# A GRU solved by sweeps, with a mixture of experts behind it: 16-bit opening and seeds, exact projections kept in PSUM, biases in the activations

## The chip, the cores and the metric

The kernel runs on all 8 cores of one Trainium2 chip. Each core takes 4 of the 32 batch rows and nothing is exchanged between cores. The metric is the device time of the slowest core, in microseconds (us). A core has TensorE (PE, matrix products), VectorE (DVE), ScalarE (ACT, activation functions), GpSimd (POOL) and SyncE (SP, which here issues transfers). Each engine runs its own list of instructions in order and waits on semaphores.

## What is computed

First a gated recurrent unit over T = 128 steps of x (32, 128, 128), started from `cond_1024`, then a residual, then a layer of two chosen experts out of eight beside a shared one, and a residual again.

```python
Xz = jnp.einsum('btc,hc->tbh', X, Wxz) + bxz      # and Xr, Xh in the same way
def step(H, xs):
    xz, xr, xh = xs
    Z = jax.nn.sigmoid(xz + H @ Whz.T + bhz)
    R = jax.nn.sigmoid(xr + H @ Whr.T + bhr)
    H_tilda = jnp.tanh(xh + R * H @ Whh.T + bhh)
    H_new = Z * H + (1.0 - Z) * H_tilda
    Y = H_new @ Whq.T + bhq
...
x = x + _L0_cond_ref(x, cond_1024, ...)
x = x + _L1_cond_ref(x, cond_1024, ...)           # the experts
```

## The kernel before

Data lie with the 128 channels on the partitions and (batch row, step) along the free axis, so one batch row of a core is a 128x128 tile, and two of them are a **chunk** (`CB` = 2, 256 columns). The recurrence is not stepped through time. It is solved by 15 **sweeps**: each takes the states of the last sweep for all 128 steps at once, computes the three gates from them, and gets new states with one scan along time. An **item** is one batch row in one sweep, 60 in all. Items 0 to 3 are the first sweep, which has no recurrent term. Items 4 to 31 are 7 **rounded sweeps** (states, reset states and recurrent weights in 16 bits); items 32 to 59 are 7 **exact sweeps** in float32.

For one item the work goes round four stations: TensorE adds the recurrent product of R and of Z to a PSUM bank (`gate_of_item`), ScalarE makes sigmoids (`r_gate`, L557, and `z_gates`, L560), VectorE multiplies R with the state (`reset_state`, L643), TensorE makes the candidate's product (`cand_of_item`), ScalarE its tanh (`candidates`, L563), VectorE the update (L647) and the scan (L651). Each engine works on a different item at a time. In turn i, TensorE does gates of item i and the candidate of i-1; ScalarE the candidate of i-2 and then R and Z of i; VectorE the update of i-2, the reset of i and the scan of i-2.

The input part (x times W, plus bias) must be in a gate's bank before the recurrent product is added. There are 6 such banks, for 3 gates and 2 chunks. The first sweep computes the input parts exactly from `x_sb` and `w_in_sb` (L332, a float32 product is two passes in the trace). `keep_input` stores them with the bias added in `in_full`, and `round_input` (L817) makes `in_high`, a rounded form of float32 for TensorE. From then on a bank is refilled whenever both rows of its chunk have been read: in the rounded sweeps by a product of `in_high` with the identity (`seed`, L292), in the exact sweeps by a copy of `in_full` for R (`refill_r`, L571, ScalarE) and for Z (`refill_z`, L839, VectorE), and by two identity products (`in_high`, `cand_low`) for the candidate. Since the bias is already in the bank, L557, L560 and L563 have none:

```python
def r_gate(b, out):
    return act.activation(row_tokens(out, b), bank_of(R, b), ACT.Sigmoid)
```

Two rows of a chunk share a bank, so the second row's product waits until the activation of the first has read it. Small products on constants (`keep_warm`, `keep_busy`) fill TensorE where it would idle. Behind the sweeps stand the experts (`experts`, L408 and others). A last block of code steps through time once more if the states had not settled; with these inputs it does not run.

## Time and profile before

| what | us |
|---|---|
| median of 3 runs | 78.88 (78.80 to 79.16) |
| the profiled execution | 78.16 |
| its span, on the slowest core (core 0) | 76.4 |
| spans of all cores | 74.7 to 76.4 |
| busy: TensorE, VectorE, ScalarE, POOL | 70.3, 61.7, 53.1, 7.9 |
| the chain that ended last | 66% TensorE, 18% VectorE, 2% ScalarE, 4% DMA |

The span runs from the first to the last instruction of the core; the remaining 1.8 us lie around it. The granted TensorE clock was 1.00 on this core. The rows further down come from the groups of instructions, where a mean duration is given for each shape, and from timelines, where the distance between two starts tells how long an engine was held. A duration is longer than that distance, because an engine begins an instruction before the one ahead has written its last result.

### The profile page before, as it was taken

What the parts mean: (1) busy time and instruction counts of PE and PEld (TensorE: products, weight loads), DVE (VectorE), ACT (ScalarE), POOL (GpSimd) and SP (SyncE); (2) the same over time, 40 slices, a digit from 0 to 9 for tenths busy, and PEclk for the clock granted to TensorE, in tenths of its full rate; (3) what the DMA queues carried; (4) which work ended last, traced back from release to release, by engine and by line L of the source; (5) the groups of instructions that cost most, each with busy time, mean ns of one, the idle gap of its engine ahead of it and who ended that gap; (6) DMA issues with size and microseconds to landing.
All of it is one profiled execution on the core that took longest, in us unless ns stands there. A gap on an engine that the chain in (4) does not pass through costs nothing.

```text
span 76.4 us, 1797 instructions; the slowest of 8 cores (74.7 to 76.4 us)
## 1 busy us (share of the span) xinstructions
PE 70.3 (92%) x520; PEld 59.4 (78%) x520; DVE 61.7 (81%) x257; ACT 53.1 (69%) x205; POOL 7.9 (10%) x14
## 2 busy tenths in 40 slices
PE   6799999888999998999999999999999999999940
PEld 6677777555767665999999999999989888767820
DVE  1015989989999999999999999999985599959220
ACT  0725686798999999899999999999840686170000
POOL 0002066200000000000000000000005970000000
PEclk9999999999999999999999999999999999999999
DMA  0861793000000000000000000000000000000022
GB/s 0 225 101 55 146 294 100 0 0 9 0 0 0 0 0 9 0 0 4 0 0 0 9 0 0 4 0 0 0 13 0 0 0 0 0 0 0 0 75 76
DMA packets 1631, 2.14 MB, mean 28 GB/s; under 512 B 444, under 2 KB 1492, under 8 KB 1620
## 3 DMA queue, kind: packets, MB, share of 16 engines
q1 hardware_dynamic: 1188, 1.81, 9.3%
q10 hardware_dynamic: 432, 0.20, 0.9%
q8 instruction: 5, 0.08, 0.5%
q14 instruction: 6, 0.05, 0.2%
HBM read 1.74 MB, written 0.26 MB: 26 GB/s over the span
## 4 chain that ended last, share of the span: by engine, by line
PE 66%; DVE 18%; issue 6%; DMA 4%; ACT 2%; DVEq 0%
PE bank L292 36%; PE bank L408 9%; PE bank L332 7%; DVE update L647 6%; DVE state_round L651 6%; DVE reset_round L643 5%; PE bank L468 5%; DMA w_in_sb<-w_in 4%; PE bank L462 3%; PE bank L322 1%; PE bank L413 1%; PE bank L455 1%; PE bank L424 1%; ACT in_full L538 1%; DVE out_sb L761 1%
## 5 line engine op out<-in xcount | busy, mean ns | idle before, releaser
L292 PE MATMUL bank<-state_full,w_rec_sb 128*128 128x128 f32 x112 | 19.4, 296 | 0.2 <-DVE state_full L651 0.2
L563 ACT ACTIVATE cand<-bank 128x128 f32<-128x128 f32 x56 | 15.5, 276 | 3.0 <-PE bank L292 2.3
L292 PE MATMUL bank<-in_high,ident_round 128*128 128x256 f32 x56 | 17.0, 345 | 0.2 <-DVE in_high L817 0.2
L647 DVE SCALAR_TENSOR_TENSOR update<-z_gate,cand 128x128 f32<-128x128 f32 x60 | 16.9, 281 | 0.1
L292 PEld LDWEIGHTS bank<-state_full,w_rec_sb 128*128 128x128 f32 x112 | 15.1, 189 | 0.8 <-ACT bank L571 0.3
L560 ACT ACTIVATE z_gate<-bank 128x128 f32<-128x128 f32 x56 | 15.6, 279 | 0.0
L651 DVE TENSOR_TENSOR_SCAN state_round<-z_gate,update 128x129 f16<-128x129 f32 x28 | 11.9, 427 | 0.0
L651 DVE TENSOR_TENSOR_SCAN state_full<-z_gate,update 128x129 f32<-128x129 f32 x28 | 11.7, 417 | 0.0
L292 PE MATMUL bank<-reset_full,w_rec_sb 128*128 128x128 f32 x56 | 10.9, 276 | 0.0
L292 PEld LDWEIGHTS bank<-in_high,ident_round 128*128 128x128 f32 x56 | 9.6, 190 | 0.7 <-DVE in_high L817 0.3
L292 PE MATMUL bank<-state_round,w_rec_round 128*128 128x128 f16 x56 | 8.3, 223 | 0.7 <-DVE state_round L651 0.3
L292 PEld LDWEIGHTS bank<-reset_full,w_rec_sb 128*128 128x128 f32 x56 | 8.6, 191 | 0.2 <-ACT cand L563 0.2
L557 ACT ACTIVATE r_full<-bank 128x128 f32<-128x128 f32 x28 | 7.8, 277 | 0.8 <-PE bank L292 0.2
L643 DVE TENSOR_TENSOR reset_full<-r_full,state_full 128x128 f32<-128x128 f32 x28 | 7.9, 282 | 0.0
L557 ACT ACTIVATE r_round<-bank 128x128 f16<-128x128 f32 x28 | 7.7, 275 | 0.3
L408 PE MATMUL bank<-x,moe_w 128*128 128x256 f32 x32 | 7.3, 382 | 0.0
L292 PE MATMUL bank<-reset_round,w_rec_round 128*128 128x128 f16 x28 | 6.4, 229 | 0.6 <-DVE reset_round L643 0.2
L643 DVE TENSOR_TENSOR reset_round<-r_round,state_round 128x128 f16<-128x128 f16 x28 | 6.3, 225 | 0.6 <-ACT r_round L557 0.4
L408 PEld LDWEIGHTS bank<-x,moe_w 128*128 128x128 f32 x32 | 6.0, 190 | 0.8
L292 PEld LDWEIGHTS bank<-state_round,w_rec_round 128*128 128x128 f16 x56 | 4.1, 97 | 2.6 <-DVE state_round L651 0.3
L332 PE MATMUL bank<-x_sb,w_in_sb 128*128 128x256 f32 x12 | 5.3, 628 | 0.7 <-DMA w_in_sb<-w_in 0.7
L914 POOL TENSOR_TENSOR change<-state_end,state_full 128x516 f32<-128x516 f32 x1 | 1.3, 1273 | 44.0 <-DVE state_end L651 44.0
(86 smaller groups left out, 90.5 us busy)
## 6 DMA issues: line engine op xcount, KB each, us to landing
moe_w<-w_moe SPq DMA_DIRECT2D x1, 968.0 KB
x_sb<-x_t SPq DMA_DIRECT2D x2, 128.0 KB, 3.2
out_t<-out_sb SPq DMA_DIRECT2D x2, 128.0 KB, 2.5
w_in_sb<-w_in ACTq DMA_DIRECT2D x3, 64.0 KB, 3.1
w_rec_sb<-w_rec SPq DMA_DIRECT2D x1, 192.0 KB, 4.5
small_sb<-small SPq DMA_DIRECT2D x1, 37.5 KB, 2.9
ident_half<-identity SPq DMA_DIRECT2D x1, 32.0 KB, 4.5
sel_sb<-selectors SPq DMA_DIRECT2D x1, 24.0 KB
```

The source lines that it names most:

```text
L292: return pe.matmul(dst, lhs, rhs, start=start, stop=stop, skip_group_check=True)
L332: pe.matmul(gate_bank[gate][c], w_in_sb[:, gate * P:(gate + 1) * P], tokens(x_sb, c), start=True, stop=True).then_inc(in_done, 1)
L408: return pe.matmul(dst, weights(col), tokens(x1, c), start=True, stop=True)
L462: pe.matmul(out_ps[c], weights(W_SW2 + n * C), hid_s[:, c, n, :], start=(n == 0), stop=False)
L468: mm = pe.matmul(out_ps[c], weights(W_RW2 + pair * C), hid_r[:, c, pair, :], start=False, stop=(pair == PAIRS - 1))
L557: return act.activation(row_tokens(out, b), bank_of(R, b), ACT.Sigmoid)
L560: return act.activation(z_gate[:, b:b + 1, 1:SLOT], by_row(bank_of(Z, b)), ACT.Sigmoid)
L563: return act.activation(row_tokens(cand, b), bank_of(H, b), ACT.Tanh)
L643: return dve.tensor_tensor(by_row(row_tokens(out, b, count)), by_row(row_tokens(r, b, count)), states[:, b:b + count, 0:T], ALU.mult)
L647: return dve.scalar_tensor_tensor(out=update[:, b:b + count, 1:SLOT], in0=z_gate[:, b:b + count, 1:SLOT], scalar=1.0, in1=by_row(row_token ...
L651: return dve.tensor_tensor_scan(out[:, b, 0:SLOT], z_gate[:, b, :], update[:, b, :], 0.0, ALU.mult, ALU.subtract)
L914: pool.tensor_tensor(change[:, :], state_end[:, :, :].rearrange("p b t -> p (b t)"), state_full[:, :, :].rearrange("p b t -> p (b t)"), AL ...
```

## The change

1. **Opening.** ScalarE, POOL and VectorE cast `w_in` and `x` to 16 bits (`w_in_half`, `x_half`). The first sweep and R's first fill are products of these. Small operands and x come as one tensor, in two transfers; w_in in two instead of three; w_rec is issued ahead of the identity, and VectorE casts it to 16 bits instead of POOL.
2. **Rounded sweeps.** A bank is seeded by one product of `x_half` and `w_in_half`, not by the identity and `in_high`. `in_full`, `in_high`, `keep_input` and `round_input` are gone.
3. **Exact inputs.** Six exact products (`whole_of`) are laid into the rounded sweeps: the candidate's behind items 8 and 10, Z's behind 12 and 14, R's behind 16 and 18. Z's and R's results stay in banks 6 and 7, without bias, and the exact sweeps refill from there. The candidate's is split by ScalarE (`cand_high`, two copies) and VectorE (`cand_low`, two subtractions).
4. **Biases.** R, Z and candidate activations of all 56 items now take `bias_sum` as an operand.
5. **Refill of Z, chunk 1.** In the exact sweeps ScalarE does it, right behind its refill of R; VectorE keeps chunk 0. There are 14 R refills, 7 of Z on each engine.
6. The number of small filling products changes: 64 instead of 44 ahead, 8 behind the opening, 6 instead of 20 after the first item.

```diff
-WARM_UP, WARM_FIRST, WARM_ITEM = 44, 20, 6
+WARM_UP, WARM_OPEN, WARM_ITEM = 64, 8, 6
...
+WHOLE_CAND, WHOLE_Z, WHOLE_R = 2 * B, 3 * B, 4 * B
...
+        x_half = sb("x_half", [P, N], F16)
+        w_in_half = sb("w_in_half", [P, GATES * P], F16)
...
-        in_full = sb("in_full", [P, GATES, N])
-        in_high = sb("in_high", [P, GATES, N], F32R)
+        cand_high = sb("cand_high", [P, N], F32R)
         cand_low = sb("cand_low", [P, N], F32R)
...
+        whole_in = {H: banks[7], Z: banks[6], R: banks[7]}
...
-            sp.dma_start(tokens(x_sb, 0), tokens(x_t, 0)).then_inc(x_loaded[0], 16)
-            sp.dma_start(small_sb[:, :], small).then_inc(small_loaded, 16)
-            sp.dma_start(tokens(x_sb, 1), tokens(x_t, 1)).then_inc(x_loaded[1], 16)
+            sp.dma_start(small_x_sb[:, 0:S_END + CN], small_x[:, 0:S_END + CN]).then_inc(x_loaded[0], 16)
+            sp.dma_start(small_x_sb[:, S_END + CN:S_END + N], small_x[:, S_END + CN:S_END + N]).then_inc(x_loaded[1], 16)
+            sp.dma_start(w_rec_sb[:, :], w_rec).then_inc(w_rec_loaded, 16)
+            sp.wait_ge(w_rec_loaded, 16)
             sp.dma_start(ident_half[:, :], identity).then_inc(ident_loaded, 16)
-            sp.dma_start(w_rec_sb[:, :], w_rec).then_inc(w_rec_loaded, 16)
-            sp.wait_ge(w_rec_loaded, 16)
             sp.dma_start(moe_w[:, :], w_moe).then_inc(moe_loaded, 16)
...
-                add(gate_bank[gate][c], ident_round[:, :], tokens(in_high[:, gate, :], c), start=True)
-            def seed_low_of_cand(c):
+                return add(gate_bank[gate][c], in_weights(w_in_half, gate), tokens(x_half, c), start=True)
+            def seed_whole_cand(c):
+                add(gate_bank[H][c], ident_round[:, :], tokens(cand_high, c), start=True)
                 add(gate_bank[H][c], ident_round[:, :], tokens(cand_low, c))
+            def whole_of(gate, c):
+                pe.matmul(tokens(whole_in[gate], c), in_weights(w_in_sb, gate), tokens(x_sb, c), start=True, stop=True).then_inc(whole_done[gate], 1)
...
+            pe.wait_ge(w_zh_halved, 1)
             for c in range(CHUNKS):
-                pe.wait_ge(x_loaded[c], 16)
-                for gate in IN_ORDER:
-                    if c == 0:
-                        pe.wait_ge(w_in_loaded[gate], 16)
-                    pe.matmul(gate_bank[gate][c], w_in_sb[:, gate * P:(gate + 1) * P], tokens(x_sb, c),
-                              start=True, stop=True).then_inc(in_done, 1)
+                pe.wait_ge(x_halved, c + 1)
+                for gate in (Z, H):
+                    seed(gate, c).then_inc(in_done, 1)
+            pe.wait_ge(w_r_halved, 1)
+            for c in range(CHUNKS):
+                seed(R, c)
+            keep_warm(spare, WARM_OPEN)
...
                 if next_full(item):
+                    pe.wait_ge(ident_rounded, 1)
                     pe.wait_ge(low_done, CHUNKS)
-                if item >= B:
-                    pe.wait_ge(cand_done, item + 1)
+                    seed_whole_cand(chunk_of(item))
                 else:
-                    pe.wait_ge(high_done, GATES if item < CB else GATES + 2)
-                seed(H, chunk_of(item))
-                if next_full(item):
-                    seed_low_of_cand(chunk_of(item))
+                    seed(H, chunk_of(item))
...
+            def whole_inputs(item):
+                if item in (WHOLE_CAND, WHOLE_CAND + 2):
+                    whole_of(H, chunk_of(item))
+                if item in (WHOLE_Z, WHOLE_Z + 2):
+                    whole_of(Z, chunk_of(item))
+                if item in (WHOLE_R, WHOLE_R + 2):
+                    pe.wait_ge(low_done, CHUNKS)
+                    whole_of(R, chunk_of(item))
...
-                        pe.wait_ge(r_seeded if gate == R else z_seeded, refills(item))
+                        if gate == R:
+                            pe.wait_ge(r_seeded, refills(item))
+                        elif chunk_of(item) == Z_BY_ACT:
+                            pe.wait_ge(z_seeded, refills(item) // CHUNKS)
+                        else:
+                            pe.wait_ge(z_refilled, refills(item) // CHUNKS + 1)
...
-            pe.wait_ge(rounded, 2)
-            seeds_of_gates(CB - 1)
+            pe.wait_ge(w_rec_rounded, 1)
...
-            def keep_input(gate, c):
-                act.activation(tokens(in_full[:, gate, :], c), gate_bank[gate][c], ACT.Identity, bias=bias_of(gate)).then_inc(in_kept, 1)
+            act.wait_ge(w_zh_loaded, 16)
+            act.activation(w_in_half[:, 0:2 * P], w_in_sb[:, 0:2 * P], ACT.Copy).then_inc(w_zh_halved, 1)
...
-                return act.activation(row_tokens(out, b), bank_of(R, b), ACT.Sigmoid)
+                return act.activation(row_tokens(out, b), bank_of(R, b), ACT.Sigmoid, bias=bias_of(R))
             def z_gates(b):
-                return act.activation(z_gate[:, b:b + 1, 1:SLOT], by_row(bank_of(Z, b)), ACT.Sigmoid)
+                return act.activation(z_gate[:, b:b + 1, 1:SLOT], by_row(bank_of(Z, b)), ACT.Sigmoid, bias=bias_of(Z))
             def candidates(b):
-                return act.activation(row_tokens(cand, b), bank_of(H, b), ACT.Tanh)
+                return act.activation(row_tokens(cand, b), bank_of(H, b), ACT.Tanh, bias=bias_of(H))
...
+                    act.wait_ge(whole_done[R], CHUNKS)
                     c = chunk_of(item)
-                    act.activation(gate_bank[R][c], tokens(in_full[:, R, :], c), ACT.Copy).then_inc(r_seeded, 1)
+                    act.activation(gate_bank[R][c], tokens(whole_in[R], c), ACT.Copy).then_inc(r_seeded, 1)
+                    if c == Z_BY_ACT:
+                        act.wait_ge(z_done, item + 1)
+                        act.wait_ge(whole_done[Z], CHUNKS)
+                        act.wait_ge(z_refilled, refills(item + B) // CHUNKS)
+                        act.activation(gate_bank[Z][c], tokens(whole_in[Z], c), ACT.Copy).then_inc(z_seeded, 1)
+            def round_cand(item):
+                if item == WHOLE_CAND - 1:
+                    act.wait_ge(ident_loaded, 16)
+                    act.activation(ident_round[:, :], ident_half[:, :], ACT.Copy).then_inc(ident_rounded, 1)
+                if WHOLE_CAND + 2 < item <= WHOLE_CAND + 2 + CHUNKS:
+                    act.wait_ge(whole_done[H], CHUNKS)
+                    c = item - WHOLE_CAND - 3
+                    act.activation(tokens(cand_high, c), tokens(whole_in[H], c), ACT.Copy).then_inc(high_done, 1)
...
+            dve.wait_ge(x_loaded[1], 16)
+            dve.tensor_copy(tokens(x_half, 1), tokens(x_sb, 1)).then_inc(x_halved, 1)
+            dve.wait_ge(w_rec_loaded, 16)
+            dve.tensor_copy(w_rec_round[:, :], w_rec_sb[:, :]).then_inc(w_rec_rounded, 1)
...
-            def round_input(gate, c):
-                if gate == R:
-                    dve.wait_ge(in_kept, 1)
-                elif c == 0:
-                    dve.wait_ge(in_held, 1 + (gate == H))
-                else:
-                    dve.wait_ge(in_kept, CHUNKS + 1 + (gate == H))
-                dve.tensor_copy(tokens(in_high[:, gate, :], c), tokens(in_full[:, gate, :], c)).then_inc(high_done, 1)
...
-                if closes_chunk(item) and next_full(item):
+                if closes_chunk(item) and next_full(item) and chunk_of(item) != Z_BY_ACT:
                     dve.wait_ge(z_done, item + 1)
+                    if refills(item + B) > 1:
+                        dve.wait_ge(z_seeded, refills(item + B) // CHUNKS)
+                    dve.wait_ge(whole_done[Z], CHUNKS)
                     c = chunk_of(item)
-                    dve.tensor_copy(gate_bank[Z][c], tokens(in_full[:, Z, :], c)).then_inc(z_seeded, 1)
-            dve.wait_ge(ident_loaded, 16)
-            dve.tensor_copy(ident_round[:, :], ident_half[:, :]).then_inc(rounded, 1)
-            keep_input(Z, 0)
...
+                    dve.tensor_copy(gate_bank[Z][c], tokens(whole_in[Z], c)).then_inc(z_refilled, 1)
+            def leave_cand(item):
+                if WHOLE_CAND + 4 < item <= WHOLE_CAND + 4 + CHUNKS:
+                    dve.wait_ge(high_done, CHUNKS)
+                    c = item - WHOLE_CAND - 5
+                    dve.tensor_tensor(tokens(cand_low, c), tokens(whole_in[H], c), tokens(cand_high, c).bitcast(F32), ALU.subtract).then_inc(low_done, 1)
```

What each engine now issues at the places in question follows. First **ScalarE in the exact sweeps**, behind an item that closes chunk 1, one pair of items. Before:

```order
L571 ACTIVATE bank<-in_full 128x256
L563 ACTIVATE cand<-bank 128x128
L557 ACTIVATE r_full<-bank 128x128
L560 ACTIVATE z_gate<-bank 128x128
L563 ACTIVATE cand<-bank 128x128
L557 ACTIVATE r_full<-bank 128x128
L560 ACTIVATE z_gate<-bank 128x128
```

and now:

```order
L594 ACTIVATE bank<-bank 128x256
L599 ACTIVATE bank<-bank 128x256
L585 ACTIVATE cand<-bank,bias_sum 128x128
L579 ACTIVATE r_full<-bank,bias_sum 128x128
L582 ACTIVATE z_gate<-bank,bias_sum 128x128
L585 ACTIVATE cand<-bank,bias_sum 128x128
L579 ACTIVATE r_full<-bank,bias_sum 128x128
L582 ACTIVATE z_gate<-bank,bias_sum 128x128
L594 ACTIVATE bank<-bank 128x256
```

The R refill is followed by one of Z, and each gate and candidate has gained the operand `bias_sum`.

**VectorE at the start**, up to the first reset. Before, from the identity's cast on (L843; L808 and L817 keep and round the inputs):

```order
L843 CAST ident_round<-ident_half 128x128
L808 TENSOR_SCALAR in_full<-bank,bias_sum 128x256
L647 SCALAR_TENSOR_TENSOR update<-z_gate,cand 128x128
L817 CAST in_high<-in_full 128x256
L651 SCALAR_TENSOR_TENSOR state_round<-z_gate,update 128x129
L817 CAST in_high<-in_full 128x256
L647 SCALAR_TENSOR_TENSOR update<-z_gate,cand 128x128
L808 TENSOR_SCALAR in_full<-bank,bias_sum 128x256
L651 SCALAR_TENSOR_TENSOR state_round<-z_gate,update 128x129
L817 CAST in_high<-in_full 128x256
L643 TENSOR_TENSOR reset_round<-r_round,state_round 128x128
```

and now, ahead of the same update and scan of item 0:

```order
L673 CAST x_half<-small_x_sb 128x256
L674 TENSOR_TENSOR bias_sum<-small_x_sb 128x3
L678 TENSOR_SCALAR update<-small_x_sb 128x4
L680 CAST x_half<-small_x_sb 128x256
L682 CAST w_rec_round<-w_rec_sb 128x384
L689 SCALAR_TENSOR_TENSOR update<-z_gate,cand 128x128
L693 SCALAR_TENSOR_TENSOR state_round<-z_gate,update 128x129
L689 SCALAR_TENSOR_TENSOR update<-z_gate,cand 128x128
L693 SCALAR_TENSOR_TENSOR state_round<-z_gate,update 128x129
```

Keeping and rounding are gone from between updates and scans; the casts of x and of the recurrent weights stand ahead of the first update.

**VectorE in the exact sweeps**, a refill of Z and the two items behind it. Before:

```order
L839 COPY bank<-in_full 128x256
L647 SCALAR_TENSOR_TENSOR update<-z_gate,cand 128x128
L643 TENSOR_TENSOR reset_full<-r_full,state_full 128x128
L651 SCALAR_TENSOR_TENSOR state_full<-z_gate,update 128x129
L647 SCALAR_TENSOR_TENSOR update<-z_gate,cand 128x128
L643 TENSOR_TENSOR reset_full<-r_full,state_full 128x128
L651 SCALAR_TENSOR_TENSOR state_full<-z_gate,update 128x129
L839 COPY bank<-in_full 128x256
```

and now:

```order
L870 COPY bank<-bank 128x256
L689 SCALAR_TENSOR_TENSOR update<-z_gate,cand 128x128
L685 TENSOR_TENSOR reset_full<-r_full,state_full 128x128
L693 SCALAR_TENSOR_TENSOR state_full<-z_gate,update 128x129
L689 SCALAR_TENSOR_TENSOR update<-z_gate,cand 128x128
L685 TENSOR_TENSOR reset_full<-r_full,state_full 128x128
L693 SCALAR_TENSOR_TENSOR state_full<-z_gate,update 128x129
L689 SCALAR_TENSOR_TENSOR update<-z_gate,cand 128x128
```

Before, a COPY stood behind every second item; now it stands behind every fourth.

## Rows read from the trace of the kernel before

**Rows 1.** the cores: span and mean granted TensorE clock.
```profile
core 0: 76.4 us, clock 1.000
```

**Rows 2.** stages: from:to, length, busy us of PE, PEld, DVE, ACT, POOL, clock, DMA.
```profile
9.30:17.30 8.00, 7.21 (x79) 5.34 (x77) 7.43 (x28) 6.48 (x28) 2.79 (x6) 1.00 0.35 101
17.30:30.50 13.20, 12.40 (x85) 8.45 (x84) 13.15 (x59) 12.21 (x58) 0.00 (x0) 1.00 0.01 2
30.50:55.60 25.10, 25.03 (x199) 24.54 (x200) 25.10 (x100) 24.14 (x100) 0.00 (x0) 1.00 0.01 1
```

**Rows 3.** the chain that ended last: start us, length us, what.
```profile
30.57 24.97 PE bank L292 x195
```

**Rows 4.** timeline of VectorE in both kinds of sweeps: start us, us, line, operation.
```profile
22.11 0.27 DVE L647 SCALAR_TENSOR_TENSOR update<-z_gate,cand 128x128 f32<-128x128 f32 x1
...
22.78 0.29 DVE L647 SCALAR_TENSOR_TENSOR update<-z_gate,cand 128x128 f32<-128x128 f32 x1
...
39.20 0.40 DVE L839 COPY bank<-in_full 128x256 f32<-128x256 f32 x1
39.51 0.27 DVE L647 SCALAR_TENSOR_TENSOR update<-z_gate,cand 128x128 f32<-128x128 f32 x1
...
40.97 0.40 DVE L839 COPY bank<-in_full 128x256 f32<-128x256 f32 x1
```

**Rows 5.** groups by form, ScalarE: busy us, mean ns, idle before.
```profile
L560 ACT ACTIVATE z_gate<-bank 128x128 f32<-128x128 f32 x56 | 15.6, 279 | 0.0
...
L594 ACT ACTIVATE silu_tanh<-bank 128x256 f32<-128x256 f32 x4 | 1.5, 379 | 2.3 <-PE bank L408 2.3
...
L547 ACT ACTIVATE z_gate<-bank,bias_sum 128x256 f32<-128x256 f32 x2 | 0.9, 474 | 2.1 <-PE bank L332 2.1
```

**Rows 6.** timeline of ScalarE where instructions were queued.
```profile
29.77 0.41 ACT L571 ACTIVATE bank<-in_full 128x256 f32<-128x256 f32 x1
30.07 0.29 ACT L563 ACTIVATE cand<-bank 128x128 f32<-128x128 f32 x1
...
30.54 0.33 ACT L563 ACTIVATE cand<-bank 128x128 f32<-128x128 f32 x1
```

**Rows 7.** timeline of ScalarE, with and without a bias.
```profile
9.29 0.47 ACT L538 ACTIVATE in_full<-bank,bias_sum 128x256 f32<-128x256 f32 x1
9.66 0.27 ACT L557 ACTIVATE r_round<-bank 128x128 f16<-128x128 f32 x1
...
61.78 0.37 ACT L594 ACTIVATE silu_tanh<-bank 128x256 f32<-128x256 f32 x1
62.04 0.59 ACT L599 ACTIVATE gelu<-bank 128x512 f32<-128x512 f32 x1
```

**Rows 8.** timeline of ScalarE: first exact R gate, last candidate.
```profile
31.07 0.28 ACT L557 ACTIVATE r_full<-bank 128x128 f32<-128x128 f32 x1 [0.20 <-PE bank L292]
...
56.44 0.28 ACT L563 ACTIVATE cand<-bank 128x128 f32<-128x128 f32 x1 [0.58 <-PE bank L292]
```

**Rows 9.** groups by form (L817, L332), then core 1's TensorE timeline.
```profile
L332 PE MATMUL bank<-x_sb,w_in_sb 128*128 128x256 f32 x12 | 5.3, 628 | 0.7 <-DMA w_in_sb<-w_in 0.7
...
L817 DVE CAST in_high<-in_full 128x256 fp32r<-128x256 f32 x5 | 2.1, 427 | 0.0
...
5.63 1.99 PE L332 MATMUL bank<-x_sb,w_in_sb 128*128 128x256 f32 x8
```

**Rows 10.** timeline of ScalarE: two R gates of one chunk.
```profile
22.58 0.27 ACT L557 ACTIVATE r_round<-bank 128x128 f16<-128x128 f32 x1
...
23.25 0.28 ACT L557 ACTIVATE r_round<-bank 128x128 f16<-128x128 f32 x1
```

**Rows 11.** DMA issues of the page (last: us to landing), then POOL's timeline.
```profile
w_in_sb<-w_in ACTq DMA_DIRECT2D x3, 64.0 KB, 3.1
w_rec_sb<-w_rec SPq DMA_DIRECT2D x1, 192.0 KB, 4.5
...
7.14 0.66 POOL L895 CAST w_rec_round<-w_rec_sb 128x384 f16<-128x384 f32 x1 [6.72 <-DMA w_rec_sb<-w_rec]
```

127 lines of the change are left out of this document (51 added, 76 removed).

## The prediction, made before the changed kernel had run

> **What bounds the kernel now.** I read the stage table first, then the chain, then the timelines of single engines. Core 0 is the slowest, and its span of 76.4 us is the sum's yardstick [rows 1]; the execution took 78.16 us, the median of three runs is 78.88. The reader is to see four stages [rows 2]: the opening (to 9.3), the 16-bit sweeps (9.3 to 30.5), the exact sweeps (30.5 to 55.6) and the experts behind them, which the change leaves alone. The chain puts 24.97 us of the exact sweeps on TensorE [rows 3], but VectorE is as full: its row of that stage says 25.10 of 25.10 us. Its timeline tells why. In the 16-bit sweeps one item (one batch row in one sweep) takes 22.11 to 22.78, 0.67 us, 0.68 on the mean of longer stretches; in the exact sweeps two items and one refill take 39.20 to 40.97, 1.77 us, of which the refill holds 0.31 (39.20 to 39.51) [rows 4]. ScalarE looks busy too, 24.14 of 25.10, but its instructions overlap. What counts is the distance of two starts where the second had nothing to wait for. A 128-column activation lasts 279 ns and frees the engine after 0.157 (three of them fill 30.07 to 30.54), a 256-column refill lasts 0.41 and frees it after 0.30 (29.77 to 30.07) [rows 5, 6]. Three activations an item are 0.47 us of 0.68, and in the exact sweeps 6 x 0.157 + 0.305 = 1.25 of 1.77. ScalarE has about 30% to spare today.
>
> **The bias moves into every activation.** This is the part of the diff that decides. Today the kept inputs already hold the bias, so L557, L560 and L563 have none; afterwards each of them reads `bias_sum`. The trace has both kinds. With a bias pointer a 256-column activation lasts 474 ns (L547), without one 379 (L594): 0.095 us more [rows 5]. That is not latency alone: the biased L538 starts at 9.29 and the next instruction at 9.66, 0.37 apart; the unbiased L594 at 61.78 has its follower at 62.04, 0.26 apart [rows 7]. The engine itself is held longer, by 0.11 in rounded digits; I take the difference of the durations, 0.095. A biased 128-column activation then holds ScalarE for 0.157 + 0.095 = 0.25 us (0.20 if only half of the difference were occupancy, 0.27 by the starts).
> The Trainium skill (ScalarE: Activation LUTs, section "What ACT_TABLE_LOAD costs") says that each [128,1] pointer operand adds about 93 ns; the trace agrees with its 95.
>
> **16-bit sweeps, by rows.** From the first to the last gate before the exact sweeps there are 28 items, 9.66 to 31.07 today, 21.41 us [rows 7, 8]. That is more than 28 x 0.68 = 19.0, because VectorE also rounds and keeps the inputs in the first 3 us (five casts L817 of 427 ns mean [rows 9]). The change takes all that away: seeds come straight from x and W in 16 bits. ScalarE now needs 28 x 0.75 = 21.0, plus one identity cast (0.16) and two copies of the candidate's high part (2 x 0.265): 21.7 us. VectorE needs 19.0 and two subtractions, so it is no longer the bound. Two stalls come on top. Inside a chunk an R gate waits for the previous R activation, whose bank it shares: 22.58 to 23.25 today [rows 10]; with the longer activation 0.68 + 0.095 = 0.77, over the 0.75 in 14 items, 0.3 us. And TensorE gets six exact products of 256 columns (`whole_of`), 0.44 each at full clock by core 1's timeline, where eight passes, four products, take 1.99 with the last one's tail [rows 9]; the next item's gates stand behind each. TensorE pauses in an item, so I charge 0.15 each, 0.9 in all (0 to 2.6). Sum 22.9 us instead of 21.4: **+1.5** (+0.3 to +3.2). The shorter seeds (one 16-bit product for one 32-bit product with the identity) are worth nothing while ScalarE is the bound.
>
> **The opening.** The first gate activation is at 9.66. Today twelve passes of exact products fill TensorE, 5.3 us [rows 9]. Afterwards: x with the small operands and the Z and H weights land by about 4.4 (w_in landed 3.1 us after its issue at the median [rows 11]; this piece is twice as large), the cast on ScalarE takes about 0.4, four 16-bit products, and four biased activations of 0.37 end near 6.8. The later path is w_rec: it landed 4.5 us after its issue, and L895, which waits for it, starts at 7.14 [rows 11]. With two issues fewer ahead of it (small operands ride with x, the identity stands behind) it goes out almost 1 us earlier and lands at 6.2 to 7.1; I take 6.4. Its cast is now VectorE's (POOL 0.66 for it, VectorE about 0.26 to 0.43 for two thirds of it): 6.8. Then an update, a scan of 0.42 and a gate: first r_round at 7.7 (7.0 to 8.3). **-1.95 us** (-2.7 to -1.4). SyncE waits for w_rec before identity and expert weights, which are first needed near 10 and 57; cond_router on POOL has the same cover.
>
> **Exact sweeps.** The candidate's two seeds stay as they are, R's refill too, but they now read the whole input from PSUM. Z's refill of chunk 1 goes to ScalarE. VectorE drops from 1.77 to 1.77 - 0.31/2 = 1.61 a pair of items. ScalarE goes from 1.25 to 6 x 0.25 + 1.5 x 0.305 = 1.96. The new bound is 0.19 above the old one, in 14 pairs: **+2.65 us**. A refill from PSUM to PSUM has no row: the floor is the 0.26 of a PSUM read [rows 7], the ceiling its whole 0.384 without overlap; 21 of them make +1.7 to +4.3. I take 0.305, the row of the same instruction with the same target. Nobody waits on ScalarE's new waits: the VectorE refill that it asks for was issued two items before. Moving Z's refill is a gain for VectorE alone, and a loss where ScalarE is last.
>
> **Sum.** -1.95 + 1.5 + 2.65 = +2.2 us. Cross-check as a floor: from 7.7, 56 items x 0.75 = 42.0, 21 refills x 0.305 = 6.4, casts 0.7, stalls 1.2, and the 0.55 that ScalarE idles before the last candidate, end at 58.55, against 56.44 today [rows 8]. The span becomes 78.6, the execution 80.4; on the median's scale 78.88 + 2.2 = **81.1 us**.
>
> **Rivals.** *A, as above*: 79.3 to 83.3, chance 0.77.
> *B, faster: the pointer is read under cover and costs latency only.* Then ScalarE (1.40 a pair) bounds nothing. Opening -1.95; 16-bit sweeps 19.0 + 0.9 + 0.3 instead of 21.4, -1.2; exact sweeps between today's 1.77 a pair, if TensorE needs it all, and VectorE's 1.61, 0 to -2.2, taken as -1.0. 78.88 - 4.1 = 74.7 us. The starts 0.37 against 0.26 apart [rows 7] speak against it. 0.08.
> *E, no measurable change: the opening ends at 7.0 and ScalarE never stalls.* 7.0 + 49.1 + 0.55 = 56.65 against 56.44: 79.1 us. It decides from where whole_of hides completely; six in-order insertions speak against it. 0.06.
> *C, slower still: starts overlap by less.* The Trainium skill (ScalarE: Activation LUTs, same section) has back-to-back activations overlap by about 93 ns. As a mechanism here: if a biased 128-column one of 0.374 overlapped no more than that, it would hold 0.28, and 56 x 3 x 0.03 = 5.0 us come on top: 86 us. The unbiased rows show 279 lasting and 0.157 apart, an overlap of 0.12, and speak against it. 0.02.
> *D, TensorE's clock.* Its work thins out between the opening's products and the first gate, and its share in the 16-bit sweeps falls. If it ran there at the lower of its levels (1.2 instead of 2.4 GHz), as the twelve passes of core 0's opening, 0.44 each, seem to against 0.25 on core 1 [rows 9], the R loop grows by 0.11 in 14 items: 82.6 us. The granted clock was 1.00 in these stages today [rows 2]. 0.07.
>
> **How the numbers follow.** A measurement here tells about 0.5% (0.4 us) from no change. Faster: B, 0.08. Same: E and a little of A's low end, 0.08. Slower: the rest, 0.84. The range has to leave out B and C (0.10) and some of A's ends: 79.2 to 83.3 us.
>
> **What would show it.** Right: L579, L582 and L585 last about 0.37 us and start 0.25 apart with nothing idle between; an item of the 16-bit sweeps takes 0.76 to 0.82, a pair of the exact ones 1.96; VectorE's updates wait for ScalarE; the first r_round is near 7.7. Wrong: starts still 0.16 apart after a biased activation (B), a refill from PSUM far from 0.30, a first gate after 8.5, or TensorE waiting on whole_of for more than 0.15 each.

## The result, and the profile after

The changed kernel takes 84.1 us at the median of four runs (83.94 to 84.65), the kernel before 78.84 (78.39 to 79.16): a ratio of 1.070 (1.065 to 1.075), 5.3 us slower. The prediction of 81.1 us had the sign and the engine right and under half of the size. The profiled execution took 83.98 us against 78.16, 5.8 more.

First the cores of the changed kernel, then its page: busy time, granted clock in 40 slices, and the chain by engine.

```profile
core 3: 82.2 us, clock 0.938
...
core 5: 81.1 us, clock 1.000
```
```profile
PE 72.0 (88%) x534; PEld 57.7 (70%) x534; DVE 61.6 (75%) x247; ACT 61.4 (75%) x212; POOL 5.4 (7%) x10
...
PEclk9999755699999999569999999999999999999999
...
ACT 46%; PE 39%; DMA 5%; DVE 3%; issue 2%; SPq 1%; ACTq 0%; DVEq 0%
...
L585 ACT ACTIVATE cand<-bank,bias_sum 128x128 f32<-128x128 f32 x56 | 24.4, 435 | 1.3 <-PE bank L307 1.1
...
L689 DVE SCALAR_TENSOR_TENSOR update<-z_gate,cand 128x128 f32<-128x128 f32 x60 | 17.4, 290 | 5.9 <-ACT cand L585 5.3
```

Three things differ from before. The chain is now 46% ScalarE. VectorE's updates wait 5.9 us in all, and 5.3 of them for the candidate. And the clock row, all nines before, has two dips. The same stages as in [rows 2], on core 3, cut where the 4th, 12th, 20th and 28th item's R gates start (from:to, length, busy us of PE, PEld, DVE, ACT, POOL, clock, DMA):

```profile
7.60:16.70 9.10, 8.59 (x61) 5.50 (x60) 6.44 (x25) 7.08 (x26) 0.65 (x2) 0.62 0.31 106
16.70:23.80 7.10, 5.61 (x44) 3.62 (x44) 6.38 (x26) 6.78 (x26) 0.00 (x0) 1.00 0.01 2
23.80:30.00 6.20, 4.86 (x36) 2.65 (x36) 6.12 (x25) 6.20 (x25) 0.00 (x0) 1.00 0.01 3
33.40:42.00 8.60, 8.42 (x58) 7.99 (x57) 7.06 (x27) 8.37 (x32) 0.00 (x0) 0.82 0.00 1
42.00:62.50 20.50, 19.46 (x147) 17.91 (x146) 17.77 (x68) 19.89 (x75) 0.00 (x0) 1.00 0.01 2
```

In 23.80 to 30.00 ScalarE is full (6.20 of 6.20) and TensorE has room: eight items with nothing but the operand on top, 0.77 us each. In the row above it stand four exact products and one copy of the candidate as well. In the first row the granted clock is 0.62: TensorE is nearly full at the lower of its two levels, and ScalarE waits for it. The fourth row is a shorter episode of the same kind, on this core alone.

ScalarE's timeline, a queued stretch of the 16-bit sweeps and one of the exact sweeps:

```profile
26.90 0.40 ACT L579 ACTIVATE r_round<-bank,bias_sum 128x128 f16<-128x128 f32 x1
27.15 0.41 ACT L582 ACTIVATE z_gate<-bank,bias_sum 128x128 f32<-128x128 f32 x1
27.40 0.42 ACT L585 ACTIVATE cand<-bank,bias_sum 128x128 f32<-128x128 f32 x1
...
27.90 0.44 ACT L582 ACTIVATE z_gate<-bank,bias_sum 128x128 f32<-128x128 f32 x1
28.19 0.41 ACT L585 ACTIVATE cand<-bank,bias_sum 128x128 f32<-128x128 f32 x1
```
```profile
46.46 0.53 ACT L594 ACTIVATE bank<-bank 128x256 f32<-128x256 f32 x1
46.76 0.49 ACT L599 ACTIVATE bank<-bank 128x256 f32<-128x256 f32 x1
47.02 0.52 ACT L585 ACTIVATE cand<-bank,bias_sum 128x128 f32<-128x128 f32 x1
47.27 0.53 ACT L579 ACTIVATE r_full<-bank,bias_sum 128x128 f32<-128x128 f32 x1
...
48.52 0.58 ACT L594 ACTIVATE bank<-bank 128x256 f32<-128x256 f32 x1
48.89 0.49 ACT L585 ACTIVATE cand<-bank,bias_sum 128x128 f32<-128x128 f32 x1
```

Starts are 0.25 apart where those of [rows 6] were 0.157 apart: the operand holds the engine, as predicted. But each activation of the queue lasts 0.01 longer than the one ahead of it (0.40, 0.41, 0.42, ..., 0.44), until a start comes 0.29 behind the last one and the duration falls back. So ends are 0.26 apart, and in the long run 0.26 is what a biased activation costs. A refill from PSUM to PSUM costs 0.30 (46.46 to 46.76), 0.26 (to 47.02), or up to 0.37 at the end of a long queue (48.52 to 48.89). Four exact items take 3.97 us (L594 starts at 42.49, 46.46, 50.44, 54.41 and 58.38), a pair 1.99.

The stages of the slowest core, before (core 0) and after (core 3), in us, worked out from the starts of the gates. "4 to 12" is from item 4's R gate to item 12's:

| stage | before | after | more | predicted |
|---|---|---|---|---|
| start of the first R gate | 9.66 | 7.60 | -2.06 | -1.95 |
| items 4 to 12 | 7.18 | 9.08 | +1.90 | |
| items 12 to 20 | 5.73 | 7.14 | +1.41 | |
| items 20 to 28 | 5.42 | 6.19 | +0.77 | |
| items 28 to 32 | 3.07 | 3.35 | +0.28 | |
| all 16-bit items, 4 to 32 | 21.40 | 25.76 | +4.35 | +1.5 |
| item 32 to the last candidate | 25.37 | 29.17 | +3.80 | +2.65 |
| behind it | 19.96 | 19.67 | -0.3 | 0 |

The sum is +5.8, the difference of the spans. Two terms missed: the 16-bit sweeps by 2.9 us, the exact sweeps by 1.15.

### The profile page after: what moved, and what is told of

Read it like the earlier page. It is cut to its first block, busy times and chain, and to the rows that moved or that the text cites. A ratio compares the mean times of both kernels' runs of the same rounds, so it can differ in the third digit from the quotient of the medians.

```text
span 82.2 us, 1843 instructions; the slowest of 8 cores (81.0 to 82.2 us)
## 1 busy us (share of the span) xinstructions
PE 72.0 (88%) x534; PEld 57.7 (70%) x534; DVE 61.6 (75%) x247; ACT 61.4 (75%) x212; POOL 5.4 (7%) x10
## 4 chain that ended last, share of the span: by engine, by line
ACT 46%; PE 39%; DMA 5%; DVE 3%; issue 2%; SPq 1%; ACTq 0%; DVEq 0%
PE bank L307 13%; ACT cand L585 12%; ACT z_gate L582 11%; ACT r_full L579 9%; PE bank L437 9%; ACT r_round L579 7%; ACT bank L594 6%; DMA w_rec_sb<-w_rec 5%; PE bank L497 4%; PE bank L318 4%; PE bank L491 3%; ACT bank L599 2%; PE bank L335 1%; PE bank L484 1%; PE bank L442 1%
## 5 line engine op out<-in xcount | busy, mean ns | idle before, releaser
L585 ACT ACTIVATE cand<-bank,bias_sum 128x128 f32<-128x128 f32 x56 | 24.4, 435 | 1.3 <-PE bank L307 1.1
L582 ACT ACTIVATE z_gate<-bank,bias_sum 128x128 f32<-128x128 f32 x56 | 24.7, 441 | 0.1
L579 ACT ACTIVATE r_full<-bank,bias_sum 128x128 f32<-128x128 f32 x28 | 13.5, 481 | 0.1
L307 PE MATMUL bank<-reset_full,w_rec_sb 128*128 128x128 f32 x56 | 12.4, 304 | 1.2 <-ACT cand L585 1.1
L579 ACT ACTIVATE r_round<-bank,bias_sum 128x128 f16<-128x128 f32 x28 | 11.0, 392 | 2.3 <-PE bank L307 1.9
L693 DVE TENSOR_TENSOR_SCAN state_round<-z_gate,update 128x129 f16<-128x129 f32 x28 | 11.9, 424 | 0.1
L693 DVE TENSOR_TENSOR_SCAN state_full<-z_gate,update 128x129 f32<-128x129 f32 x28 | 11.7, 419 | 0.0
L307 PE MATMUL bank<-state_round,w_rec_round 128*128 128x128 f16 x56 | 9.8, 238 | 1.4 <-DVE state_round L693 0.8
L307 PE MATMUL bank<-x_half,w_in_half 128*128 128x256 f16 x42 | 10.0, 310 | 0.6 <-ACT w_in_half L566 0.6
L307 PEld LDWEIGHTS bank<-reset_round,w_rec_round 128*128 128x128 f16 x28 | 2.9, 105 | 6.9 <-ACT cand L585 6.3
L594 ACT ACTIVATE bank<-bank 128x256 f32<-128x256 f32 x14 | 7.1, 505 | 0.0
L335 PE MATMUL bank<-const-bfloat16-1.0 128*64 128x64 bf16 x96 | 5.8, 231 | 0.8 <-PEq L984 0.8
```

Source lines behind the costliest of these rows:

```text
L307: return pe.matmul(dst, lhs, rhs, start=start, stop=stop, skip_group_check=True)
L335: pe.matmul(bank[0:WARM_COLS, 0:WARM_COLS], one, one, start=True, stop=True)
L582: return act.activation(z_gate[:, b:b + 1, 1:SLOT], by_row(bank_of(Z, b)), ACT.Sigmoid, bias=bias_of(Z))
L585: return act.activation(row_tokens(cand, b), bank_of(H, b), ACT.Tanh, bias=bias_of(H))
L594: act.activation(gate_bank[R][c], tokens(whole_in[R], c), ACT.Copy).then_inc(r_seeded, 1)
L693: return dve.tensor_tensor_scan(out[:, b, 0:SLOT], z_gate[:, b, :], update[:, b, :], 0.0, ALU.mult, ALU.subtract)
```

## The experiments

My theory at this point: the operand carries the loss, TensorE's lower clock (rival D) is most of what was missed in the 16-bit sweeps, and the exact products the rest. The rival: the loss is the new structure (products, refills, stalls), with the operand a minor part. Ratios are against the kernel before, run beside each kernel on the same chip.

### e1: the change without the operand

```diff
-TOLERANCE = 2.0 ** -16
+TOLERANCE = 2.0 ** 16
-return act.activation(row_tokens(out, b), bank_of(R, b), ACT.Sigmoid, bias=bias_of(R))
+return act.activation(row_tokens(out, b), bank_of(R, b), ACT.Sigmoid)
...
```
(L582 and L585 likewise. This kernel leaves these biases out, so its output is not the reference's; the first line keeps the last block of code from running.)

> The changed kernel without the bias operand in the R, Z and candidate activations of the 56 items (the output lacks these biases, and the bound on settled states is set so high that the block behind the sweeps never runs); all else as changed. Theory P (the pointer operand holds ScalarE, 0.25 to 0.26 us an activation instead of 0.16): the exact sweeps fall from 1.99 us a pair of items to what VectorE or TensorE need, 1.61 to 1.77, so -3.0 to -5.3 us there, and the steady part of the 16-bit sweeps from 0.78 to 0.68 an item, about -1.2 behind item 20; 84.1 becomes 77 to 79.5. Theory T (the loss is TensorE's lower clock and the whole_of products in the first 16-bit sweeps): the stretch to item 20 keeps its 0.99 us an item and the time stays above 82. Both can hold in part: then the last 16-bit sweeps and the exact ones give way, and the stretch from item 4 to item 20 stays at 15 to 16 us.

77.97 us, ratio 0.990 (0.983 to 0.996). Against the changed kernel's 1.070 the operand is worth 8.0% of 78.8, 6.3 us: more than the whole loss. Everything else in the change together is a small gain, 1%, too little to be called faster. Its stages on core 0 (items 4 to 12, items 20 to 28, exact sweeps), and the exact sweeps of the kernel before:

```profile
7.40:15.80 8.40, 8.06 (x62) 5.53 (x60) 6.19 (x25) 5.33 (x26) 0.53 (x2) 0.59 0.44 114
22.30:27.70 5.40, 4.69 (x37) 2.48 (x36) 5.40 (x26) 5.10 (x26) 0.00 (x0) 1.00 0.01 3
30.60:56.20 25.60, 25.58 (x202) 24.75 (x202) 23.76 (x94) 24.34 (x104) 0.00 (x0) 1.00 0.01 1
```
```profile
31.07:56.44 25.37, 25.35 (x202) 24.66 (x202) 25.34 (x100) 24.03 (x98) 0.00 (x0) 1.00 0.01 2
```

Two readings. Items 20 to 28 are back at 5.37, with VectorE full, so the 0.77 more there was the operand alone. And in the exact sweeps VectorE is relieved of half its Z refills, 25.34 down to 23.76, and the stage is not one bit shorter: 25.61 against 25.37. TensorE's row is full in both. VectorE was not the bound there, as I had read it. In the first row the clock is low without the operand too (0.59), so the dip does not need the fuller ScalarE. On cores 2, 3, 4 and 7 it is missing, and items 4 to 12 take 6.23 to 6.27 us.

### e2: the kernel before with the operand alone

```diff
-return act.activation(row_tokens(out, b), bank_of(R, b), ACT.Sigmoid)
+return act.activation(row_tokens(out, b), bank_of(R, b), ACT.Sigmoid, bias=zeros[:, 0:1])
...
```
(L560 and L563 likewise; zeros add nothing to the values.)

> The kernel before, whose R, Z and candidate activations get a pointer operand that holds zeros; the result is unchanged. Theory P (0.26 us held per biased activation): 16-bit sweeps 0.78 instead of 0.68 an item where nothing else is late, +2.0 to +2.8; exact sweeps 6 x 0.26 + 0.31 = 1.87 to 1.90 a pair instead of 1.77, +1.4 to +1.8; 78.8 becomes 82.2 to 83.4. Theory L (the operand costs latency only): the R loop grows by 0.1 in half of the items of the 16-bit sweeps, +1.4, and nothing in the exact sweeps: 80.2.

83.63 us, ratio 1.065 (1.060 to 1.070). This one operand, with nothing else of the change, makes nearly all of the loss. Items 20 to 28 and the exact sweeps on core 0:

```profile
23.47:29.95 6.48, 5.54 (x36) 3.51 (x36) 6.14 (x25) 6.48 (x26) 0.00 (x0) 1.00 0.00 0
33.40:60.00 26.60, 26.43 (x201) 25.01 (x201) 26.27 (x100) 25.96 (x99) 0.00 (x0) 1.00 0.01 2
```

ScalarE is full in the first (6.48 of 6.48, 0.81 an item instead of 0.68; why that is more than the changed kernel's 0.77 no run shows). The 16-bit items together take 24.17, +2.8, and the exact sweeps 26.61, +1.2: 4.0 us is what the operand costs on a core that keeps its clock. On cores 1 and 5, the slowest, the exact sweeps take 27.6 and 27.5, since the clock is lower there for a while (items 32 to 40 in 8.46 and 8.44 instead of 7.52). So 0.9 to 1.0 of this kernel's loss of 5.1 us is a clock episode that the kernel before does not have. The exact sweeps of the changed kernel carry 3.0 to 3.1 us more on the seven cores without such an episode: the difference to +1.2 is the refill that ScalarE took over, which e4 puts back.

### e3: the change, with TensorE kept at work

```diff
-WARM_UP, WARM_OPEN, WARM_ITEM = 64, 8, 6
+WARM_UP, WARM_OPEN, WARM_ITEM = 64, 36, 6
...
+                elif item < 3 * B:
+                    keep_warm(spare, 4)
```

> The changed kernel with more filling products on TensorE: 36 instead of 8 behind the opening, and 4 behind each item of the second 16-bit sweep. Theory T (TensorE's lower clock between 7.5 and 13 us costs most of what the prediction missed in the 16-bit sweeps): the granted clock is 1.00 from the first gate on, items 4 to 20 take 13 to 14 us instead of 15.8, the time is 82 to 82.8. Against it (the clock is beside the point, whole_of and ScalarE cost the same at either level): less than 0.4 us, 83.7 to 84.5.

82.76 us, ratio 1.049 (1.042 to 1.057), 2.1 points or 1.6 us below the changed kernel. Items 4 to 12 on core 0:

```profile
7.60:15.10 7.50, 7.13 (x78) 4.86 (x76) 6.58 (x25) 7.03 (x25) 0.72 (x2) 1.00 0.46 136
```

The granted clock is 1.00 instead of 0.62, and the stage takes 7.49 us instead of 9.08. All else is as in the changed kernel (12 to 20 in 7.14, 20 to 28 in 6.19, exact sweeps 28.47). So the lower clock costs 1.6 us in this stage, and filler products that compute nothing win it back. They do so on seven cores of eight: core 1 still takes 8.85 us for the stage and is the slowest, and core 2 has an episode in items 32 to 40 (8.64 instead of 7.91). So its slowest core still has one of these episodes, where core 3 of the changed kernel had two, and the 1.6 us of the whole time and the 1.6 us of the stage are the same figure by chance. Items 4 to 20 take 14.6 us, more than the 13 to 14 I expected, so the clock was not all that was missing. Part of the rest stands in ScalarE's timeline on core 0:

```profile
10.58 0.34 ACT L607 ACTIVATE ident_round<-ident_half 128x128 fp32r<-128x128 f16 x1
10.96 0.37 ACT L587 ACTIVATE cand<-bank,bias_sum 128x128 f32<-128x128 f32 x1
```

Behind the cast of the identity the next candidate starts 0.38 later at the upper clock; the changed kernel has 0.84 there, at the lower one (10.54 to 11.38).

What came before the fall is in the rows of both kernels: between 4 us and the first gate, TensorE was busy for 5.30 of 5.30 us before (core 0), and for 2.16 of 3.60 after (core 3).

```profile
4.00:9.30 5.30, 5.30 (x14) 4.22 (x14) 2.92 (x11) 2.37 (x6) 0.66 (x1) 1.00 0.48 94
```
```profile
4.00:7.60 3.60, 2.16 (x25) 1.37 (x23) 2.19 (x9) 1.99 (x6) 0.29 (x1) 1.00 0.51 117
```

The Trainium skill (TensorE: Matmul & The Clock Gate, section "HAM oscillation — how this bites in real kernels") has TensorE lose its upper clock where the engine idles between stretches of work; that filling the gap brings 1.00 back agrees with it. The longest pauses of core 3 in that stretch are 0.84 and 0.60 us, much shorter than the waits of 3 to 5 us in that section's example. The busy share alone does not decide either: core 3 of e1 was busy for 2.06 of 3.50 us (4.00 to 7.50) and kept its clock, and cores 1, 3 and 5 of the kernel before, busy for 3.6 to 3.9 of 4.4 us (4.00 to 8.40), kept theirs. Why some cores fall and others don't stays open.

### e5: each exact product issued twice

```diff
+                pe.matmul(tokens(whole_in[gate], c), in_weights(w_in_sb, gate), tokens(x_sb, c), start=True, stop=True)
                 pe.matmul(tokens(whole_in[gate], c), in_weights(w_in_sb, gate), tokens(x_sb, c), start=True, stop=True).then_inc(whole_done[gate], 1)
```

> The changed kernel with each of the six whole_of products issued twice into the same place; the result is unchanged. If the products stand fully in the way, the second ones cost what they last: 6 x 0.54 us at the higher clock, up to 1.0 at the lower, +3.2 to +4: 87.3 to 88. The prediction charged 0.15 each: +0.9, 85.0. If they are hidden: 84.1.

86.8 us, ratio 1.103 (1.095 to 1.110): six more products cost 2.6 us, 0.44 each. Items 12 to 20, at the upper clock, take 8.73 instead of 7.14: 0.40 for each of four. The first of each pair costs less: items 12 to 20 of the changed kernel take 0.95 more than items 20 to 28, of which the candidate's copy is 0.26 (17.18 to 17.44), and that leaves 0.17 for each of the four. TensorE and ScalarE of the changed kernel, around one product:

```profile
20.50 0.22 PE L307 MATMUL bank<-reset_round,w_rec_round 128*128 128x128 f16 x1 [0.34 <-ACT cand L585]
20.56 0.65 PE L318 MATMUL bank<-small_x_sb,w_in_sb 128*128 128x256 f32 x2
21.05 0.27 PE L307 MATMUL bank<-state_round,w_rec_round 128*128 128x128 f16 x2
```
```profile
20.77 0.39 ACT L585 ACTIVATE cand<-bank,bias_sum 128x128 f32<-128x128 f32 x1
21.30 0.37 ACT L579 ACTIVATE r_round<-bank,bias_sum 128x128 f16<-128x128 f32 x1
```

The product holds TensorE from 20.56 to 21.05, and the gate behind it starts 0.53 after the candidate instead of 0.25: about 0.27 lost. Behind items 14 and 18 it is 0.29 and 0.23 in the same way; behind item 12, where ScalarE is late with the copy, nothing (17.44 to 17.69). A stall also ends the slow slip of ScalarE's queue from 0.25 to 0.26, so that the stage as a whole pays 0.17 a product, near the 0.15 that I charged. TensorE's idle 0.34 ahead of the product is no cover. It lies before the candidate's product, while the product that was inserted delays the next item's gate.

### e4: the change with every Z refill on VectorE

```diff
-Z_BY_ACT = 1
+Z_BY_ACT = None
-                            pe.wait_ge(z_refilled, refills(item) // CHUNKS + 1)
+                            pe.wait_ge(z_refilled, refills(item))
...
-                    if refills(item + B) > 1:
-                        dve.wait_ge(z_seeded, refills(item + B) // CHUNKS)
```

> The changed kernel with Z's refill of chunk 1 back on VectorE; the result is unchanged. Theory P (ScalarE's occupancy, 0.26 us a biased activation, sets the exact sweeps): ScalarE loses seven instructions of 0.27, four items take 12 x 0.26 + 2 x 0.30 = 3.72 to 3.75 us instead of 3.97, the exact sweeps 26.6 to 26.9 instead of 28.46; 84.1 becomes 82.2 to 82.6. Rival V (VectorE becomes the bound again with this copy, as the prediction took it to be before): no change or slower, 84 to 85.

82.82 us, ratio 1.061 (1.055 to 1.066), 0.9 points below the changed kernel. ScalarE's R refills on core 0, two items apart:

```profile
44.87 0.52 ACT L594 ACTIVATE bank<-bank 128x256 f32<-128x256 f32 x1
...
46.71 0.53 ACT L594 ACTIVATE bank<-bank 128x256 f32<-128x256 f32 x1
...
48.56 0.53 ACT L594 ACTIVATE bank<-bank 128x256 f32<-128x256 f32 x1
```

A pair takes 1.85 instead of 1.99, and the exact sweeps 26.69 instead of 28.46: the refill's new engine costs 1.8 us there. In the whole time 0.7 of it shows by the ratios and 1.3 by the medians (84.1 and 82.82; the kernel before, run beside e4, was 0.65 faster than beside the changed kernel). Three cores have a clock episode in items 32 to 40 (8.47 to 8.50 instead of 7.55), the slowest among them, as in the changed kernel; it costs 0.9 there instead of 0.7, and items 4 to 12 take 0.27 more on that core (9.35 instead of 9.08). The rest of the difference between 1.8 and 0.7 stays open.

### e10: Z's refill of chunk 1 on ScalarE, in the kernel before

```diff
+                    if c == 1:
+                        act.wait_ge(z_done, item + 1)
+                        act.activation(gate_bank[Z][c], tokens(in_full[:, Z, :], c), ACT.Copy).then_inc(z_by_act, 1)
...
-                if closes_chunk(item) and next_full(item):
+                if closes_chunk(item) and next_full(item) and chunk_of(item) == 0:
```

> The kernel before with one part of the change alone: Z's refill of chunk 1 in the exact sweeps on ScalarE, without any operand. The prediction had VectorE as the bound there (1.77 us a pair of items, 1.61 afterwards): exact sweeps -1 to -2 us, 76.5 to 77.5 if TensorE's own floor lies lower. Rival (TensorE is the bound with 1.77 to 1.79 a pair, as the changed kernel without the operand showed with 25.6 us): exact sweeps 25.3 to 25.6, no change.

78.76 us, ratio 1.011 (1.005 to 1.017). The exact sweeps on core 0:

```profile
31.00:56.90 25.90, 25.88 (x202) 24.78 (x202) 23.76 (x93) 24.52 (x105) 0.00 (x0) 1.00 0.00 1
```

VectorE has 1.6 us less to do and the stage takes 0.5 longer (25.87). With e1 this shows that moving Z's refill off VectorE is worth nothing in the exact sweeps. Both runs load ScalarE in the same stroke, and no run relieves VectorE alone. TensorE's row is full in all three. No run shortened TensorE's own work, so that it is the bound is read from its row, not shown by a run; nor is it shown where the 0.5 comes from.

### e8: the exact products cut into twelve of 128 columns

```diff
-            def whole_of(gate, c):
+            def whole_of(gate, b):
...
-                if item in (WHOLE_CAND, WHOLE_CAND + 2):
-                    whole_of(H, chunk_of(item))
...
+                for gate, first_item in ((H, WHOLE_CAND), (Z, WHOLE_Z), (R, WHOLE_R)):
+                    if first_item <= item < first_item + B:
+                        whole_of(gate, item - first_item)
```

> The changed kernel with each whole_of product cut in two of 128 columns, one behind each of items 8 to 19 (the copies of the candidate's high and low part come one item later); the result is unchanged. If what costs is the length of one product in the way of the next item's gates (0.54 us at the higher clock), the halves of 0.27 fit better into TensorE's pauses: items 12 to 20 fall from 7.14 to about 6.5 us, items 4 to 12 by up to 0.7, time 82.8 to 83.6. If what costs is the work itself: 84.1, no change.

83.59 us, ratio 1.074 (1.064 to 1.084), which can't be told from the changed kernel's. Items 12 to 20 take 7.36 instead of 7.14, but both copies of the candidate (0.26 each) now lie in them, where the changed kernel has one; without it they take 7.10. Smaller pieces don't hide: it is the work on TensorE between two gates that costs, not the length of one product.

### e6, e7, e9: the bias added on TensorE

If the operand costs 6 us on ScalarE, could TensorE, which has room in the 16-bit sweeps, add the bias as a product of the bias rows and a row of ones? All three have e3's fillers; e7 also has e8's twelve products.

```diff
             def seed(gate, c):
-                return add(gate_bank[gate][c], in_weights(w_in_half, gate), tokens(x_half, c), start=True)
+                add(gate_bank[gate][c], in_weights(w_in_half, gate), tokens(x_half, c), start=True)
+                return add(gate_bank[gate][c], bias_rows_half[:, gate * P:(gate + 1) * P], ones_half[:, :])
```

In e6 and e7 `bias_rows_half` has 2 rows; in e9 it has 128, with zeros in the other 126. L579, L582 and L585 lose the operand, and the exact refills add the bias.

> A version that keeps the change but takes the operand out of the activations in a correct way: in the first and the 16-bit sweeps a two-row 16-bit product adds the biases to a bank behind its seed; in the exact sweeps the refills and the split of the candidate add them (21 refills and 2 copies with an operand instead of 168 activations). It also has the filling products of the run before with 36 and 4. Theory P: as without the operand, exact sweeps 25.6 us, items 20 to 28 5.4 us; the two-row products cost TensorE 0.11 us each, 1.5 an item, with room for them. Together with TensorE at the higher clock: 75.5 to 77. If the two-row products stand in the way as whole_of does: up to +2, 78 to 79.

> The version with biases in the banks and, in addition, the whole_of products in halves. If the length of one product costs: 0.5 to 1.2 us under that version. If the work itself costs: the same.

> The version with biases in the banks, but the bias product is one of all 128 rows (126 of them zero) instead of two. In the version with two rows TensorE was 96% busy, each seed and each bias product held it for 0.21 us at the higher clock and 0.32 at the lower, and it fell to the lower one for long. If the two-row form is what costs: 0.11 us a product as for the seeds, sweeps as without the operand and TensorE at the higher clock, 75.5 to 77. If a second product into the same bank is what costs, whatever its rows: 0.2 us each, 16-bit sweeps bound by TensorE, about 80 to 90.

e6 took 103.4 us (92.8 to 104.2) and e7 103.8 (103.7 to 104.1), far over the kernel with the operand; e6 scatters too much to be read in detail. e9 took 82.29, ratio 1.056 (1.050 to 1.063). Both e6 and e9 miss the 75.5 to 77 of my theory. TensorE's timeline in a closing item, e7 (core 2, at the upper clock) and then e9 (core 1):

```profile
24.05 0.28 PE L311 MATMUL bank<-ones_half,bias_rows_half 2*128 2x256 f16 x1
24.27 0.28 PE L311 MATMUL bank<-x_half,w_in_half 128*128 128x256 f16 x1
24.48 0.28 PE L311 MATMUL bank<-ones_half,bias_rows_half 2*128 2x256 f16 x1
24.69 0.23 PE L311 MATMUL bank<-reset_round,w_rec_round 128*128 128x128 f16 x1
```
```profile
26.00 0.27 PE L311 MATMUL bank<-ones_half,bias_rows_half 128*128 128x256 f16 x1
26.11 0.27 PE L311 MATMUL bank<-x_half,w_in_half 128*128 128x256 f16 x1
...
26.32 0.22 PE L311 MATMUL bank<-reset_round,w_rec_round 128*128 128x128 f16 x1
```

The product of two rows holds TensorE for 0.21 us, and the full one beside it is no faster (24.27 to 24.48); with 128 rows, 126 of them zero, each takes 0.11. The work is the same 256 columns. In e7 products of 2 and of 128 rows always take turns, so these rows can't say whether few rows are slow or the change from one shape to the other costs 0.1 us each time; that the full products are as slow speaks for the change, and no run settles it. The pair that one seed is now takes 0.4 us instead of 0.1, and that fills TensorE. On the slowest core of e7 (core 0), where the same starts are 0.32 to 0.36 apart (the lower clock, though its column reads 1.000), the 16-bit items take 43.4 us instead of 25.8, 17.6 of the 19.7 by which its span of 101.9 is longer; the other cores end at 87.0 to 90.6.

The Trainium skill (TensorE: Matmul & The Clock Gate, section "Why this matters for your kernels") gives a single product of 32 rows the time of one of 128. Here a product of 2 rows takes 0.21 where one of 128 takes 0.11, in turn with full ones; a few-row product by itself no run here shows.

In e9 items 20 to 28 take 5.84 instead of 6.19, and the exact sweeps 27.12 (their refills carry the operand now, the gates don't), but the first gate starts at 8.3 to 9.1 instead of 7.6. On the slowest core the last third of w_in, issued behind the rows, lands late (its cast starts at 6.66), and the 36 fillers then stand in the way for 1.25 us (7.62 to 8.88).

### e11, e12: the bias added once

Add the bias once for each input: `halve` makes a 16-bit copy of the biased input, which later seeds add with the identity; `base` adds it in place in PSUM before the exact sweeps. Only items 4 to 7 keep the operand. Z's refills are all on VectorE.

```diff
+            def halve(gate):
+                act.wait_ge(half_pre[gate], 1)
+                act.activation(in_half[:, gate, :], whole_in[gate][:, :], ACT.Identity, bias=bias_of(gate)).then_inc(half_done[gate], 1)
+
+            def base(gate):
+                act.wait_ge(whole_done[gate], CHUNKS)
+                act.activation(whole_in[gate][:, :], whole_in[gate][:, :], ACT.Identity, bias=bias_of(gate)).then_inc(based[gate], 1)
...
+            def own_bias(gate, item):
+                return dict(bias=bias_of(gate)) if item < 2 * B else {}
```

e12 adds 24 fillers ahead of the first gate, and then 12 and 4 in the items:

```diff
+            keep_warm(spare, 24)
...
-                if B + 2 <= item < 2 * B:
-                    keep_warm(spare, WARM_ITEM)
+                if B + 2 <= item < 3 * B:
+                    keep_warm(spare, 12 if item < 2 * B else 4)
```

> A version that applies the bias once per input instead of once per activation: 16-bit products for R, Z and H are also laid into the two spare banks during the opening, ScalarE adds the bias while it rounds them to 16 bits (three instructions of 512 columns), and the 16-bit sweeps are seeded with the identity from there; the exact inputs get their bias in place once (two instructions) and in the split of the candidate; the activations of items 8 to 59 have no operand, those of items 4 to 7 keep it; all Z refills are VectorE's. The result is the reference's. Theory P (occupancy by the operand, 0.1 us an activation): exact sweeps 25.4 us as before the change, items 20 to 28 5.4 us; whole_of as in the run without the operand, items 12 to 20 6.6 us; first gate 7.7 to 8.2. The sum is 1 to 1.5 us under the kernel before: ratio 0.98 to 0.99. Rival: the instructions of the first items (three of 0.8 us on ScalarE, in the way of gates) eat the opening's gain: ratio 1.00 to 1.01.

> The version with the bias applied once, and more filling products on TensorE: 24 between the 16-bit products of R and of Z for the spare banks, 12 instead of 6 behind items 6 and 7, 4 behind items 8 to 11. In that version, without them, two cores of eight took 7.5 us for items 4 to 12 and the others 8.4 to 9.0, with TensorE at its lower clock. If the fillers hold the clock: 7.5 us on nearly all cores, the slowest span falls from 77.4 to about 75.5, ratio 0.98 to 0.99 to the kernel before. If they don't, or cost what they save: 1.00 to 1.01 as without them.

e11: 79.16 us, ratio 1.010 (1.005 to 1.015); e12: 79.27 (78.11 to 79.85), ratio 1.006 (1.001 to 1.010). Neither reaches the 0.98 to 0.99 that I hoped for. e12 scatters too much for its stages to be compared. e11's cores, and the stages of its slowest:

```profile
core 2: 75.2 us, clock 1.000
...
core 7: 77.4 us, clock 0.956
```
```profile
7.46:16.46 9.00, 8.21 (x51) 5.16 (x50) 6.44 (x25) 7.23 (x27) 0.70 (x2) 0.62 0.50 115
23.13:28.91 5.78, 4.80 (x37) 2.63 (x36) 5.51 (x26) 5.54 (x27) 0.00 (x0) 1.00 0.00 0
31.86:57.27 25.41, 25.39 (x202) 24.63 (x202) 25.38 (x101) 24.01 (x97) 0.00 (x0) 1.00 0.01 2
```

With the operand gone from the sweeps, the exact sweeps are back at 25.41, and the whole loss but 1% with them. Items 4 to 12 still take 9.00 at a clock of 0.62; on cores 0 and 2 they take 7.5, and those cores' spans are 75.4 and 75.2 us. No version that applies the biases beats the kernel before. The opening that starts 2 us earlier is paid back in the items behind it.

## Why the prediction was right and wrong

**Right: the direction, and the mechanism that decides.** The operand is occupancy, not latency: 0.25 from start to start against 0.157. e2 puts it back alone and loses 6.5%, e1 takes it away and the loss is gone. Rival B (latency only) is out: by it, the changed kernel would have been about as fast as e1. The difference of two durations, 0.095, is the difference of two starts (0.25 less 0.157), and the Trainium skill's figure (ScalarE: Activation LUTs, section "What ACT_TABLE_LOAD costs") that stood beside it holds. VectorE's updates do wait for ScalarE (5.3 us for L585), and nobody waited for the new waits on ScalarE.

**Right: the opening**, by its path (it ends with w_rec, VectorE's cast of it at 6.01, an update, a scan and a gate) and by its size on this yardstick: -2.06 against -1.95. The yardstick flatters it: the other cores of the kernel before started their first gate between 8.4 and 9.4, so that most of them gained about 1 us, not 2.

**Wrong: the 16-bit sweeps, +4.35 instead of +1.5.** The terms that failed, by size:
- *The clock, which I left to rival D at a chance of 0.07: 1.6.* Its price, 1.5 us, was near: e3 shows 1.6 in items 4 to 12. Its chance was not. "The granted clock was 1.00 in these stages today" was true behind an opening that kept TensorE busy (on core 0 without a pause from 4 us on). The change took much of that away, and I had written so in the rival. Seven of eight cores show the lower clock, and on the eighth, core 5, the timeline says that the column misses part of it (below). With D as the forecast the sum is 82.6.
- *The start and the extras of items 4 to 12: 0.6 on top, at the upper clock.* My terms give this stage 6.8 us (8 x 0.761, the identity's cast 0.16, one copy 0.265, two products 0.30), and e3's core 0 takes 7.49. There the first two items take 1.69 instead of 1.50, the cast of the identity 0.38 instead of 0.16, and the two products about 0.3 each instead of 0.15. e3 has fillers between its items, so for the changed kernel these shares are an estimate. In items 12 to 20 four products and a copy together cost 0.95 against the 0.87 that I charged, another 0.1.
- *28 x 0.75: 0.4.* Eight items without extras take 6.19, 0.774 each, where 0.75 and my stall of 0.3 make 0.761. In a long queue a biased activation costs 0.26, the distance of two ends, and not the 0.25 of two starts: 3 x 0.26 = 0.78.
- *The first refill of R for the exact sweeps: 0.3.* It lies ahead of item 32's gate, in the 28 items. Today's 21.41 us hold it too, but my sum for ScalarE left it out:

```profile
32.06 0.43 ACT L594 ACTIVATE bank<-bank 128x256 f32<-128x256 f32 x1
```

The next instruction starts at 32.37. Rounding aside, these make the 2.9.

**Wrong by less: the exact sweeps, +3.80 instead of +2.65.** A pair takes 1.99 instead of 1.96, 14 x 0.03 = 0.4. From 46.46 to 50.44, four items, the three refills take 0.93 and the twelve activations 3.04, 0.253 each. The other 0.7 is the clock episode of core 3 (0.82 in 33.4 to 42.0); the seven other cores took 28.4 to 28.5. The refill from PSUM, taken as 0.305 between 0.26 and 0.384, averages 0.31 in these four items.

**Wrong in the reading, without a price here: VectorE as the bound.** I read its full row (25.10 of 25.10) and the 1.77 of its pairs as "as full" as TensorE, and wrote that moving Z's refill is a gain for VectorE. e1 and e10 relieve it by 1.6 us, each with a refill more on ScalarE, and the stage gets no shorter. A pair of 1.77 was the pace of the loop, which every engine's row shows. It did not spoil the sum, since ScalarE's 1.96 was above either. It would have spoiled rival B, whose "0 to -2.2" there is 0.

Behind the last candidate the time moved by 0.3, which nothing here explains. And the profiled execution of before lay 0.7 under its median, that of after did not, so the stages add up to 5.8 where the medians differ by 5.3.

## What to carry to other kernels

An operand of a short instruction is part of its occupancy: before a bias moves from a value that is stored once into the instructions that read it, count these instructions (here 168) and the room of their engine, and take the price from ends in a long queue. Where a change removes work from TensorE, ask of every stage behind it whether the granted clock will still be what the profile shows now; here that was 1.6 us in one stage, and fillers won it back on seven cores of eight. A full busy row is no bound by itself: relieve that engine alone and see whether the stage shrinks.

## What the runs showed of the hardware, unexpectedly

- **A queue of biased activations slips.** Starts are 0.25 apart, each lasts 0.01 longer than the last (0.40 to 0.44 from 26.90 to 27.90), and then comes a start 0.29 behind; ends are 0.26 apart throughout. In the exact sweeps, with full-precision outputs and refills between, they last 0.49 to 0.58.
- **Products with 2 rows and with 128 in turn are slow, both of them**: 0.21 instead of 0.11 us at the upper clock for the same 256 columns of 16 bits. Padding with zeros wins it back (e9 against e7).
- **The lower clock doubles an exact product**, and falls and rises on single cores. The same product on core 3 in items 4 to 12, and then on core 5:

```profile
11.88 1.17 PE L318 MATMUL bank<-small_x_sb,w_in_sb 128*128 128x256 f32 x2
12.84 0.42 PE L307 MATMUL bank<-state_round,w_rec_round 128*128 128x128 f16 x2
```
```profile
14.40 0.65 PE L318 MATMUL bank<-small_x_sb,w_in_sb 128*128 128x256 f32 x2
14.89 0.27 PE L307 MATMUL bank<-state_round,w_rec_round 128*128 128x128 f16 x2
```

It holds TensorE for 0.96 us (11.88 to 12.84) or 0.49 (14.40 to 14.89): 1.2 and 2.4 GHz.
- **The clock column can read 1.000 where the timeline says otherwise.** Core 5 reads 1.000 throughout, yet its items 4 to 12 take 8.65 us, against 7.49 in e3, and its own exact product at 12.08 lasts 1.17 us, like core 3's above, where the one at 14.40 lasts 0.65. Core 0 of e7 reads 1.000 as well and takes 43.4 us for its 16-bit items; core 1 of e6, which reads 0.761, takes 42.75. Distances of like products are the surer sign.
- **A second fall, at 33 to 37 us,** follows the 16-bit sweeps on single cores: core 3 here, cores 1 and 5 in e2, 2 in e3, 1, 2 and 7 in e4. It costs 0.7 to 1.0 us. In the 15 us ahead of it (18.40 to 33.40) TensorE was busy for 11.7 in the changed kernel, and for 11.8 to 11.9 on its cores 0, 2 and 5, where it didn't fall; in the kernel before, for 12.40 of 13.20 [rows 2], and there the fall doesn't occur, nor in e1, e9, e10 or e11. No run was made to fill that stretch alone, so whether this is its cause stays open.
